# Context scaling between a norm's two passes, two value tiles copied by ScalarE with GpSimd's bias, scales ahead of the last exponential in two slots

### What is the reference?

```python
# H = 512, NH = 16 heads of 32, sequences of 512; per core 256 query rows
q, k, v = split(layernorm(x, ln1) @ w_qkv + b_qkv)
x = x + attention(q, k, v, mask_self) @ w_ao + b_ao
q = layernorm(x, ln2) @ w_q + b_q
k, v = split(enc @ w_kv + b_kv)
x = x + attention(q, k, v, mask_cross) @ w_co + b_co
x = x + gelu(layernorm(x, ln3) @ w1 + b1) @ w2 + b2
x = x + alpha * softmax((x @ wq.T) @ (enc @ wk.T).T / sqrt(H)) @ (enc @ wv.T) @ wo.T

def attention(q, k, v, mask):
    s = q @ k.T / sqrt(32) * mask - 10000 * (1 - mask)
    return softmax(s) @ v
```

### What was edited?

`normalise` is cut in two, `centre` and `normalise`. VectorE does the first pass at the end of slots 5, 9 and 14, then scales the context, then does the second pass. The value tiles 1 and 2 of cross-attention are no longer taken out of PSUM by VectorE with the bias added: ScalarE copies them at the end of slots 5 and 6, GpSimd adds the bias in place, and the two get semaphores of their own. In slots 8 and 14 ScalarE copies the scales before the last exponential, not after it. In slot 9 the first pass also moves ahead of `rest_of_keys("last_k", 0)`.

```diff
+COPIED = [("cross_v", 1), ("cross_v", 2)]
-READY = [(name, i) for name, i in PRODUCTS if name != "cross_q"]
+READY = [(name, i) for name, i in PRODUCTS if name != "cross_q" and (name, i) not in COPIED]
+LIGHT = (8, 14)
@@ gpsimd
+            def bias_of_values(t):
+                if t == COPIED[0][1]:
+                    pool.wait_ge(bias_v_in, 32)
+                pool.wait_ge(copied, COPIED.index(("cross_v", t)) + 1)
+                pool.tensor_tensor(values[CROSS][:, t], values[CROSS][:, t], bias_v[:], ALU.add).then_inc(valued, 1)
...
             cut_contexts(5)
+            bias_of_values(1)
             cut_contexts(6)
+            bias_of_values(2)
@@ scalar
+            def copy_values(t):
+                act.wait_ge(made, made_upto("cross_v", t))
+                act.activation(values[CROSS][:, t], work_bank("cross_v", t), ACT.Copy).then_inc(copied, 1)
@@ scalar, after_fourth
+                elif s in (5, 6):
+                    copy_values(s - 4)
@@ scalar, slot loop
                 after_third(s)
+                if s in LIGHT:
+                    take_scales(s - 1)
                 exponent(u + 3)
-                if s:
+                if s and s not in LIGHT:
                     take_scales(s - 1)
                 after_fourth(s)
@@ vector
-            def normalise(n):
+            def centre(n):
...
                 dve.scalar_tensor_tensor(xh2[:], xr[:, t], mv[:, 0, 0:1], norm_s[:], ALU.subtract, ALU.mult)\
                     .then_inc(centred, 1)
+            def normalise(n):
                 dve.wait_ge(centred, n + 1)
                 dve.wait_ge(std_done, n + 2)
                 dve.scalar_tensor_tensor(xh2[:], xh2[:], rstd[:, 0:1], norm_b[:], ALU.mult, ALU.add).then_inc(normed, 1)
@@ vector, at_the_end
                 elif s == 5:
-                    take_values(CROSS, 1)
-                    normalise(0)
-                elif s == 6:
-                    take_values(CROSS, 2)
+                    centre(0)
...
                 elif s == 9:
+                    centre(1)
                     rest_of_keys("last_k", 0)
-                    normalise(1)
...
                 elif s == 14:
-                    normalise(2)
+                    centre(2)
+            def after_scaling(s):
+                if s in (5, 9, 14):
+                    normalise((5, 9, 14).index(s))
@@ vector, slot loop
                 at_the_end(s)
                 if s:
                     scale_contexts(s - 1)
+                after_scaling(s)
@@ vector, after the slots
             moments(3)
+            centre(3)
             normalise(3)
@@ tensor, free_bank
+                elif (last, n) in COPIED:
+                    pe.wait_ge(copied, COPIED.index((last, n)) + 1)
@@ tensor, contexts
                     pe.wait_ge(ready, ready_upto("self_v" if which == SELF else "cross_v", KT - 1))
+                    if which == CROSS:
+                        pe.wait_ge(valued, len(COPIED))
```

More of the change, by code:

```diff
@@ L224, in build @@
         made, rounded, ready = sem("made"), sem("rounded"), sem("ready")
+        copied, valued = sem("copied"), sem("valued")
         q_rows, q_turned, q_hi, q_lo = sem("q_rows"), sem("q_turned"), sem("q_hi"), sem("q_lo")
```

### Where does the old version spend its time?

One profiled execution on the slowest core, in us unless ns is written; L12 is line 12 of the kernel. 1 busy time (PEld: TensorE's weight loads), 2 busy tenths in 40 slices (PEclk: granted clock), 3 DMA queues, 4 the chain that ended last, 5 costly groups with the idle time before them and its releaser, 6 DMA issues.

```text
span 262.8 us, 5393 instructions; the slowest of 8 cores (259.9 to 262.8 us)
## 1 busy us (share of the span) xinstructions
PE 237.6 (90%) x2008; PEld 192.8 (73%) x2008; DVE 178.1 (68%) x395; ACT 158.0 (60%) x346; POOL 122.8 (47%) x183
## 2 busy tenths in 40 slices
PE   0089999999999899999799999999699999999995
PEld 0077896778777677667677777668698998879795
DVE  1579808768877997668977799846584957642422
ACT  2274567678768576697676976785465445651420
POOL 1089699965158131164665731873852250170000
PEclk9999999999999999999999999999999999999999
DMA  5983796082410400104404040013076444000002
GB/s 69 317 293 82 279 309 214 19 309 75 164 40 2 162 1 2 41 2 160 116 6 162 4 150 14 0 32 131 10 252 219 163 160 160 1 2 0 0 2 80
DMA packets 6074, 27.63 MB, mean 105 GB/s; under 512 B 800, under 2 KB 1056, under 8 KB 3360
## 3 DMA queue, kind: packets, MB, share of 16 engines
q1 hardware_dynamic: 6048, 27.28, 31.8%
HBM read 26.76 MB, written 0.52 MB: 104 GB/s over the span
## 4 chain that ended last, share of the span: by engine, by line
PE 65%; DVE 9%; DMA 7%; ACT 6%; POOL 6%; issue 6%; SPq 0%; DVEq 0%; ACTq 0%; POOLq 0%
PE ps L994 13%; PE ps L976 10%; PE ps L1106 9%; PE ps L1198 8%; PE ps L1209 8%; POOL w L273 6%; DMA staged<-in_weights 4%; PE ps L1092 4%; PE ps L1128 4%; DMA xr<-in_x 3%; ACT tile L502 2%; PE ps L1253 2%; PE ps L1264 2%; PE ps L1235 2%; PE ps L1115 1%
## 5 line engine op out<-in xcount | busy, mean ns | idle before, releaser
L273 POOL TENSOR_TENSOR w<-staged,w 128x256 fp32r<-128x256 f32 x108 | 84.2, 811 | 47.7 <-ACT w L452 33.4
L512 ACT ACTIVATE pT<-ps 128x512 f32<-128x512 f32 x64 | 36.2, 592 | 26.3 <-PE ps L1106 26.0
L502 ACT ACTIVATE tile<-tile,least 128x512 f32<-128x512 f32 x64 | 45.9, 718 | 6.0 <-DVE least L742 5.5
L731 DVE SCALAR_TENSOR_TENSOR ps<-ps,mask 128x512 f32<-128x512 f32 x64 | 42.8, 691 | 3.5 <-PE ps L1092 3.5
L742 DVE CUSTOM_DVE_ANT_0 tile<-ps,away 128x512 f32<-128x512 f32 x64 | 42.4, 681 | 0.5 <-ACT away L493 0.5
L1106 PE MATMUL ps<-ident,tile 128*128 128x128 f32 x256 | 36.3, 275 | 4.2 <-DVE scaled L757 3.2
L1106 PEld LDWEIGHTS ps<-ident,tile 128*128 128x128 f32 x256 | 29.5, 140 | 13.3 <-ACT tile L502 6.3
L452 ACT ACTIVATE w<-staged 128x512 fp32r<-128x512 f32 x52 | 28.6, 620 | 6.1 <-DMA staged<-in_weights 3.5
L976 PE MATMUL ps<-enc,w 128*128 128x512 f32 x96 | 28.9, 418 | 0.0
L994 PE MATMUL ps<-w,enc 128*128 128x512 f32 x96 | 28.8, 414 | 0.0
L1198 PEld LDWEIGHTS ps<-xT,w 128*128 128x128 f32 x192 | 24.9, 191 | 3.7 <-issue 1.8
(11 more groups left out here) (99 smaller groups left out, 347.4 us busy)
## 6 DMA issues: line engine op xcount, KB each, us to landing
staged<-in_weights SPq DMA_DIRECT2D x20, 1024.0 KB, 5.3
staged<-in_enc SPq DMA_DIRECT2D x1, 1024.0 KB, 6.6
bias_out<-in_rows SPq DMA_DIRECT2D x3, 256.0 KB, 4.6
xr<-in_x SPq DMA_DIRECT2D x2, 256.0 KB, 5.6
xh<-in_x SPq DMA_DIRECT2D x2, 256.0 KB, 8.0
bias_v<-in_rows SPq DMA_DIRECT2D x2, 256.0 KB, 10.3
mask<-in_mask_self SPq DMA_DIRECT2D x1, 512.0 KB, 7.5
norm_s<-in_rows SPq DMA_DIRECT2D x2, 256.0 KB, 6.2
```

Source lines behind the costliest of these rows:

```text
L273: last = pool.tensor_tensor(block_part(n, LO)[:, c, first:first + PIECE], staged[:, n % STAGES, c, first:first + PIECE], block_part(n, HI) ...
L502: act.activation(tile[:, u % TILES], tile[:, u % TILES], ACT.Exp, scale=-1.0, bias=least[:, u % TILES:u % TILES + 1], accum_out=rowsum[:, ...
L512: act.activation(pT[:, u % P_HEADS], turn_bank(u).rearrange("p (k q) -> p k q", k=KT), ACT.Copy)\
L731: dve.scalar_tensor_tensor(score_bank(u), score_bank(u), -float(HD) ** -0.5, mask[:, t], ALU.mult, ALU.mult).then_inc(masked, 1)
```

### How fast was the old version?

| | before |
|---|---|
| median of 3 (range) | 264.89 us (264.58 to 266.51) |
| profiled execution: its own time | 264.58 us |
| its span on the slowest core | 262.8 us |
| spans of the eight cores | 259.9 to 262.8 us |
| granted clock of the cores | 0.998 to 1.0 |
| TensorE busy | 237.6 us (90%) |
| VectorE busy | 178.1 us (68%) |
| ScalarE busy | 158.0 us (60%) |
| GpSimd busy | 122.8 us (47%) |

### What happened to the run time?

The kernel now needs 0.51% less time.

The changed kernel takes 263.40 us (median of 13 runs, 263.0 to 264.02) against 264.74 us before (13 runs, 263.95 to 266.51): 0.9949 of the time, interval 0.9933 to 0.9965, so 0.5% or 1.3 us faster. 262.8 us was predicted.

A forecast was written before the change was run, and what follows sets the result against it. TensorE was taken to bound the kernel where the change acts, its idle time being the possible gain. 264.9 us less 2.7 from shorter scaling waits plus 0.6 given back made 262.8 us, range 261.6 to 264.6.

The forecast's parts named there:

- transposes of slot 5 start sooner: End of slot 5: scaling no longer behind second pass and value tile; about 0.8 of a 0.85 us wait goes.
- given back in slot 6: Slot 6: TensorE, 0.8 us early, meets a wait of some 0.3 us for the first head's probabilities.
- early scales in slot 8: Slot 8: ScalarE's scales move ahead of an exponential, shortening the wait on the scaling; counted as 0.5 us.
- transposes of slot 9 start sooner: End of slot 9: scaling ahead of the second pass starts some 1.2 us sooner, against 1.50 us of TensorE idle.
- given back in slot 10: Slot 10: the same loss as in slot 6, some 0.3 us; both together 0.6 us.
- early scales in slot 14: Slot 14: scales move ahead of an exponential that the next transposes also need; counted as only 0.2 us.
- end of the attention, to the MLP: After the slots: TensorE's own chain passes the gain on; no loss counted.
- the first wait: Slots 6 and 10: transposes' weight loads wait for the first head's probabilities, some 0.3 us each.
- VectorE starts slot 6 hardly earlier: Start of slot 6: the norm's second pass still precedes the masks; a TensorE wait of some 0.3 us follows.
- rival for no gain: All slots: probabilities keep VectorE's pace, each slot returns the previous gain, time stays 264.9 us; no separate chance given.
- the rest of the kernel is TensorE's own chain and passes the gain on: Rest of the kernel: the gain is passed on, with no loss counted.
- The value tiles cost nothing where they went: Two value tiles go into gaps of ScalarE and GpSimd, bias added long before cross contexts read it; no cost counted.

The follow-up runs named there:

- the split: Whole change with value tiles 1 and 2 back on VectorE and scales copied after the last exponential in every slot: 264.22 us, 0.9990 of before.

### Why was the prediction right, and for the wrong reason in its main step?

**The outcome and its cause.** The change made the kernel 0.5% faster, 263.40 for 264.74 us; 262.8 us was predicted, and the range held it. What made it faster is not the context scaling between the norm's two passes. With the scaling put back behind both passes and all else kept, the kernel took 261.52 us, 0.9869 of the time before for 0.9949 with the whole change. The gain comes from three other things: work that VectorE no longer does (the two value tiles), work that it does in what was idle time (in slot 9 the norm's first pass ahead of the key tile), and scales that ScalarE hands over sooner in slots 8 and 14. Value tiles and early scales gave 262.69 us by themselves, the first pass moved gave 263.18 us by itself.

A slot is the attention of four heads over 128 query rows; the lead is how much sooner TensorE reaches the same matmul than in the kernel before, counted from slot 1.

| step | predicted | lead measured |
|---|---|---|
| transposes of slot 5 start sooner | 0.8 us | 0.81 us |
| given back in slot 6 | -0.3 | -0.66 |
| early scales in slot 8 | 0.5 | 0.69 |
| transposes of slot 9 start sooner | 1.2 | 1.17 |
| given back in slot 10 | -0.3 | -0.67 |
| early scales in slot 14 | 0.2 | 0.34 |
| end of the attention, to the MLP | 0 | -0.75 |
| sum | 2.1 | 0.94 |

**The step that failed: that of a start 0.8 us sooner in slot 5 and 1.2 us in slot 9 only some 0.3 us comes back in each following slot.** The starts came as told, and so did the first wait: TensorE gave back 0.31 and 0.32 us ahead of the next transposes. But a second wait followed on the same feeder, 0.35 us each time. The first product with the transposed rows needs their low part, which VectorE makes behind the same masks; its weight loads waited 0.54 us for 0.25 in slot 6 and 0.58 for 0.29 in slot 10. What is left after both is what VectorE's masks gained. In slot 5 VectorE waited 0.47 us for ScalarE's scales with the second pass undone, so the masks started 0.20 us sooner and 0.15 us of lead was left. With the scaling last the wait partly stands (0.25 us) and 0.60 us is left. With the value tile still on VectorE the split kept 0.11 us in slot 5, so taking the tile off added only 0.04 to it. In slot 10 the masks started 1.34 us sooner and the lead is 1.34. Halving the second passes of slots 5 and 9 (half of their columns left out, 0.26 us each) raised the lead by 0.29 us at slot 7 and by 0.57 at slot 11. The prediction's remark that VectorE starts slot 6 hardly earlier was right; what it drew from it was the first wait alone. Its rival for no gain, in which each slot gives back what the one before won, is what happened in slot 6 to four fifths.

In slots 9 and 10 the change kept 0.50 us where 0.9 was counted (1.2 less 0.3), and this was credited to the wrong part. The text of the prediction did not mention the first pass moved ahead of the key tile, into 0.76 us of VectorE's idle time. That move alone, with the scaling left last, keeps 0.80 us; with the scaling between the passes, 0.50. No kernel had the scaling between the passes of slot 9 with the key tile still ahead of both, so what that order would do there by itself is not shown.

The general rule of gaps applies here with a limit. The Trainium skill, Perfetto Trace Analysis, section Optimization Strategy, has one find the gaps of the engine that bounds and make what it waits for start sooner. The trace agrees that those gaps were there and could be closed; the runs add that the gap closed in slot 5 opened again about 3 and 4.5 us later on the same engine, as two idle spells of 0.58 and 0.54 us ahead of its weight loads.

**Also missed: that the rest of the kernel is TensorE's own chain and passes the gain on.** The lead was 1.69 us at the last contexts and 0.94 us at the MLP. GpSimd adds a bias to the residual rows when the third norm ends, and from there works without a gap to the cut of context 14, which TensorE needs. Scaling first held that norm back, behind a wait of 0.84 us, so GpSimd led by only 0.30 us and TensorE waited. Letting GpSimd start after the norm's first pass, which is the last to read those rows, made the lead at the MLP 1.64 us and the time 261.99 us. In the kernel with only the norm split around the scaling and the first pass moved in slot 9 this loss was larger than all that it gained: 0.24 us behind at the MLP, 0.9990 of the time before.

**Slot 8 and slot 14.** For the scales copied ahead of an exponential 0.5 us was predicted in slot 8 and 0.2 in slot 14. The waits there were 0.55 and 0.31 us, and the lead grew by 0.69 and 0.34: this part did more than was counted. The two kernels without the early scales gain nothing in these two slots. GpSimd's chain took the gain of slot 14.

**What held.** The value tiles cost nothing where they went: ScalarE copies them in its gaps, GpSimd adds the bias at 100.63 and 109.09 us, and TensorE waits for neither. Why the number came within 0.6 us is luck in part: what came back in slots 6 and 10 was counted at less than half and the loss at the end not at all, against gains in slots 8 and 14 that were counted too low, and the time fell by more than the lead.

**The times against the leads.** The median times fell somewhat more than the leads say in several kernels: with the first pass moved alone by 1.0 to 2.1 us for a lead of 0.81. The cores' clocks tell why. Of the 31 executions of the kernel before that were measured beside the experiments and in which no core was below a granted clock of 0.99, 16 had their slowest core at 0.992 to 0.994 and took 264.5 to 266.1 us; the other 15 have a median of 264.05. Of 61 such executions of the changed kernels only 2 had a core below 0.998. Against 264.05 us the first pass moved alone is 0.9 us faster (lead 0.8), values and early scales 1.4 (1.6), the scaling last 2.6 (2.4), and the norm split around the scaling, with value tiles and scales as before, 0.2 us slower (0.2 behind). So some 0.6 us of each difference of medians comes with these clocks and not from the waits. For the whole change, which was measured in another session, the lead at the last matmul is 0.95 us of the 1.3. Why the kernel before has such a core so often and the others hardly ever is not shown.

### What carries over to other kernels?

A wait of the bounding engine that is closed by reordering another engine's queue is worth only what that other engine's next result also gains: follow the queue to the operation that feeds the next stage, and see whether it starts sooner. Put independent work into the feeding engine's idle time and take work off it; don't put a wait ahead of work that was ready. And look at every third engine that starts on the end of what was moved back: here GpSimd could start on the last reader of its rows, one pass earlier.

### What did the runs show of the hardware?

GpSimd's cast of a 128x128 context takes 0.29 us in all slots of the kernel before. In the change, where VectorE's second pass runs beside it in slots 5 and 9, it takes 0.74 us. Kernel after, slot 9:

```profile
124.52 0.74 DVE L743 SCALAR_TENSOR_TENSOR xh<-xh,rstd,norm_b 128x512 f32<-128x512 f32 x1
124.66 0.74 POOL L318 CAST queries<-scaled 128x128 fp32r<-128x128 f32 x1 [3.15 <-DVE scaled L783]
125.49 0.46 POOL L320 TENSOR_TENSOR queries<-scaled,queries 128x128 fp32r<-128x128 f32 x1
```

With the scaling last there is no such pass beside it, and all casts take 0.28 to 0.30 us again. By the Trainium skill, SBUF — State Buffer, section SBUF: two separate sides, a VectorE operation with two inputs in SBUF and a GpSimd operation that reads SBUF exclude each other for the whole instruction; the trace agrees: the cast ends 0.14 us after the pass, at 125.40 for 125.26. It cost nothing here: TensorE shows no wait on the cuts of slots 5 and 9.

TensorE's busy time rose from 237.6 to 239.0 us while the last of the same 2008 matmuls started 1.0 us sooner. The Trainium skill, Perfetto Trace Analysis, section Identifying the Most-Contended Engine, says that matmul busy time is no good measure of how near TensorE is to its peak; this pair of traces agrees, and the lead at fixed instructions was the measure that worked.
